# A two-layer graph network on one core: comparison and weighing operands moved to PSUM, the attention step reordered, scatters dealt out anew

## The chip, the cores and the metric

The kernel runs on one core of a Trainium2 chip. The core has TensorE (matrix products, into PSUM), VectorE and ScalarE (elementwise work on SBUF and PSUM), GpSimd (here it mostly issues indirect DMAs, which gather or scatter rows of DRAM by indices in SBUF) and SyncE (plain DMAs). PSUM has eight banks. The metric is the device time of one execution in microseconds (us); what counts is the median of several runs.

## The reference

There are 6250 tokens of 256 features, and a graph of 106250 edges over them (50000 random pairs in both directions and a loop at each node). What is computed, in order:

- Layer 0, a graph attention with 8 heads of 32: per head `h = x @ W`, per edge `logits = leaky_relu(s_dst[e0] + s_src[e1], 0.2)`, a softmax of these over all edges with the same destination `e0`, and `segment_sum(alpha * h[e1], e0)`.
- A lambda layer over all tokens, then a mixture of 8 experts (the best one per token, with a capacity).
- Layer 1, two graph convolutions, `segment_sum(h[src] * dinv[src] * dinv[dst], dst)`, on the same edges with self-loops added, then linear attention, and a feed-forward part for the better half of the tokens.

## The kernel before, in words

The kernel is a chain of phases. Each is a `Phase` with its own buffers and one block per engine, and the next begins when all engines are through. In this order: `rank_edges`, tables for the attention, the lambda layer (l0mix), `order_edges`, `attend`, routing, experts, the second graph's tables with the linear attention's sums (`graph_tables`), two convolutions, choosing, the feed-forward part.

**Sorting edges.** Both layers need the edges sorted by destination, in tiles of 128 slots: 928 tiles for graph 0 and 880 for graph 1. The edges stand in SBUF as 125 rows by 850 columns (`EP`, `ET`). `rank_edges` finds the slot of every edge. It counts by destination block (L435), and then for each of 49 blocks and both graphs (98 times) it marks the edges of a block (L453, `mark`), makes a running count with a scan whose first operand is a tile of ones (L458, `run`), and forms places (L464, `put`), which TensorE adds up (L501). At its end `OneHots` (L385 to L399) makes for each group of 5 columns (`GRP`) two one-hot tiles by comparing a ramp (0, 1, 2, ...) in SBUF with the edges' numbers, and TensorE counts degrees from them.

An edge reaches its slot in one of two ways. `scatter` (L506 to L510, the DMA at L509) sends one column by one indirect DMA of GpSimd, from two SBUF tiles (`row` and `slot`) to a table in DRAM. These columns are dealt over the phases by two tuples: `SENT0` for graph 0, whose entries are the column up to which ranking, the attention's tables (two entries), l0mix and `order_edges` send; and `SENT1` for graph 1 (`order_edges`, routing, experts, and the two blocks of `graph_tables`). Columns of graph 0 from `SENT0[-1]` on are not sent: in `order_edges` the class `Permute` (L651 on) places them, in groups of 5 columns, with one-hot tiles of VectorE (L667, L669) and matmuls into four PSUM banks (L684), so they are added there.

**order_edges (L707).** VectorE takes row numbers apart, runs the Permute, takes its sums out of PSUM (L758 to L762, `take_apart`, L789), and then adds what the table in DRAM has: SyncE reloads it (L749) after waiting for `16 * SENT0[-1]` scatter signals, TensorE turns it (L870), and VectorE copies it out (L794). Then each group of 1024 keys is ranked: 128 comparisons `less` of a 116x1024 tile of keys with one key of each row (L821), which TensorE adds up in two banks `ps_rank` (L881); 232 one-hot tiles `is_rank`, a ramp compared with ranks (L833), and a matmul for each that moves the payload into its place (L893). GpSimd meanwhile sends its columns of graph 0 first, then those of graph 1.

**attend (L1373).** 58 batches of 16 tiles (8 pairs, 4 groups of 4). GpSimd gathers the rows of the sources (256 values and 8 scores, L1419) into one of three tiles `got`, four at a time once TensorE has summed what was there (`summed`). For each batch VectorE makes `members` (one-hot tiles of destination against edge, L1552), the running maximum `run` (L1594), `logits` (L1577 to L1589, ready with `z_ok`), and `rescale`. ScalarE takes Exp of the logits (L1449) into the last 8 columns of `got`. `weigh(q, j)` (L1561) multiplies the 256 values of each row in a group by those 8 weights, read from the same tile. TensorE adds each pair of tiles into one of two PSUM banks `ps_sum` (L1507, `total`), and `add(q, j)` (L1545) adds a group's two pairs to the sums in SBUF and frees the banks (`added`). `peaks` (L1608 to L1626) and `ratio` (L1633 to L1637) prepare the maxima for the next batch from `flagged` (L1599 to L1602) and TensorE's `ps_max` (L1518). The step works on batch `q` and, for what comes first, on the next one, `ahead`. Its order on VectorE is written out by hand:

```
members(ahead) x4, add(q-1, 3), running(ahead), logits(q), rescale(q),
weigh 0, flagged(ahead), weigh 1, add 0, peaks(ahead), weigh 2, add 1,
ratio(ahead), weigh 3, add 2
```

Sums p0 and p1 belong to group 0, p2 and p3 to group 1, and so on; those of group 3 are added in the next step. The first `members` waits for all sums of the batch two steps back (`wait_past(dve, summed, (q - 1) * BP)`) and for the copies of the member tiles that ScalarE makes (`floats_ok`).

**graph_tables.** Its first block goes over 49 token tiles: GpSimd gathers one (L2018), then sends two columns of graph 1, and at the end 52 more (L2020, L2021); the second block sends the last 50.

## Time and profile before

| | us |
|---|---|
| median of three runs | 7063.56 (7058.53 to 7065.32) |
| profiled execution | 7088.25 |
| its span | 7086.5 |

| engine | busy us | share |
|---|---|---|
| TensorE, matmuls (PE) | 3679.7 | 52% |
| VectorE (DVE) | 3709.2 | 52% |
| ScalarE (ACT) | 827.1 | 12% |
| GpSimd (POOL) | 4680.1 | 66% |

| phase | from | to |
|---|---|---|
| ranking | 8.6 | 630.5 |
| attention's tables | 630.5 | 918.4 |
| l0mix | 918.4 | 987.5 |
| ordering | 987.5 | 1553.1 |
| attention | 1553.1 | 2973.0 |
| routing | 2973.0 | 3286.9 |
| experts | 3286.9 | 3759.1 |
| second graph's tables | 3759.1 | 4136.3 |

All later times are counted from the start of the span. A line of a group has the source line, the engine, the operation, the output and inputs by the program's names, the number of instructions, their busy time and the mean duration of one, and then the idle time of the engine ahead of them and what ended it. In a timeline the first two numbers are start and duration, and idle time ahead of a row stands in brackets. The mean granted clock of TensorE over the span is 0.671 of full speed.

### The profile page before, as it was taken

Reading aid. Unit: us, or ns where it says so; the run is one execution under the profiler, and the core shown is the slowest. Engines: PE = TensorE matmul, PEld = TensorE weight load, DVE = VectorE, ACT = ScalarE, POOL = GpSimd, SP = SyncE. Lnnn points to the kernel's source line nnn. Section 1 sums busy time; section 2 is a strip of 40 time slices with the busy share of each in tenths; the row PEclk is TensorE's granted clock in tenths of the full one; section 3 lists DMA queues with packets and bytes.
Section 4 is the critical chain, followed back from the end, with each engine's and each line's share of the span. In section 5 each row is a group of like instructions: output and inputs, shape, how many; then the busy total and the mean of one; then the engine's idle time right before and its main releaser. Section 6 shows DMA issues by size and latency. Waiting matters only on the chain. (4 is left out here: it accounts for less than half of the span.)

```text
span 7086.5 us, 75427 instructions
## 1 busy us (share of the span) xinstructions
PE 3679.7 (52%) x17639; PEld 2559.4 (36%) x17639; DVE 3709.2 (52%) x9882; ACT 827.1 (12%) x2279; POOL 4680.1 (66%) x4365
## 2 busy tenths in 40 slices
PE   3364988835666656443991373333332333333355
PEld 1133643224444444342661243333332333333233
DVE  9997469987777777741017742222223222222701
ACT  0001320002222222120110220000000000000110
POOL 0584777887777777576776647777775777777022
PEclk9875989557777777756996675555555555555577
DMA  1000110003333333502221101111113111112023
GB/s 46 1 1 11 34 37 3 1 24 98 91 92 91 92 92 91 91 1 79 73 72 32 23 8 25 25 25 25 25 26 28 24 25 25 25 25 24 6 66 88
DMA packets 259599, 296.30 MB, mean 42 GB/s; under 512 B 122794, under 2 KB 192742, under 8 KB 259414
## 3 DMA queue, kind: packets, MB, share of 16 engines
q0 software_dynamic: 157216, 209.78, 14.5%
q1 hardware_dynamic: 102198, 84.30, 3.9%
q8 instruction: 86, 1.41, 0.1%
q14 instruction: 99, 0.81, 0.0%
HBM read 243.86 MB, written 49.92 MB: 41 GB/s over the span
## 5 line engine op out<-in xcount | busy, mean ns | idle before, releaser
L509 POOL DMA_INDIRECT sorted<-row,slot x1455 | 1690.5, 1162 | 871.4 <-issue 462.7
L1318 POOL DMA_INDIRECT conv_got<-gcn_table,conv_slot x1760 | 1753.6, 996 | 663.7 <-issue 535.2
L1345 PE MATMUL conv_ps_sum<-conv_got,conv_member 128*128 128x64 f32 x3520 | 863.6, 427 | 1490.1 <-DMA conv_got<-gcn_table,conv_slot 1490.1
L1345 PEld LDWEIGHTS conv_ps_sum<-conv_got,conv_member 128*128 128x128 f32 x3520 | 783.6, 328 | 1570.2 <-issue 1548.7
L1360 DVE TENSOR_TENSOR work<-work,conv_ps_sum 128x64 f32 x1760 | 384.4, 218 | 1685.4 <-PE conv_ps_sum L1345 1559.1
L1419 POOL DMA_INDIRECT attend_got<-hs,other x928 | 1028.2, 1108 | 348.8 <-issue 269.5
L1507 PE MATMUL attend_ps_sum<-attend_got,attend_memberF 128*128 128x264 f32 x1856 | 664.7, 519 | 453.2 <-DVE attend_got L1561 246.8
L1507 PEld LDWEIGHTS attend_ps_sum<-attend_got,attend_memberF 128*128 128x128 f32 x1856 | 448.9, 254 | 615.7 <-DVE attend_got L1561 525.3
L1333 ACT COPY conv_slot<-other 128x4 int32 (+1 forms) x440 | 84.3, 193 | 2243.1 <-DMA conv_got<-gcn_table,conv_slot 2165.6
L1337 DVE TENSOR_TENSOR conv_member<-ramp,local 128x512 f32<-128x512 f32 x440 | 313.0, 712 | 0.1
L1561 DVE TENSOR_TENSOR attend_got<-attend_got 128x1024 f32<-128x1024 f32 x232 | 283.0, 1220 | 2.0
L1545 DVE TENSOR_TENSOR work<-work,attend_ps_sum 128x264 f32 x464 | 197.8, 426 | 140.9 <-PE attend_ps_sum L1507 107.1
L501 PE MATMUL rank_ps_slot<-rank_place,ident 125*125 125x512 f32 (+1 forms) x392 | 171.0, 560 | 133.8 <-DVE rank_place L464 133.7
L1932 PE MATMUL experts_ps_y<-experts_w,experts_hT 128*128 128x256 f32 (+1 forms) x1024 | 225.0, 380 | 0.8 <-ACT experts_hT L1946 0.8
L1923 PE MATMUL experts_ps_h<-experts_xT,experts_w 128*128 128x489 f32 x512 | 215.4, 579 | 1.4 <-DVE experts_xT L1956 1.4
L684 PE MATMUL order_ps_move<-order_perm_is_tile,order_perm_is_pos 125*128 125x512 f16 x980 | 203.0, 363 | 23.2 <-DVE order_perm_is_pos L669 21.5
L1552 DVE TENSOR_TENSOR attend_member<-ramp_b,local 128x512 bf16<-128x512 bf16 x232 | 147.6, 698 | 123.5 <-PE attend_ps_sum L1507 123.5
L2499 POOL DMA_INDIRECT finish_got<-chosen_out,source x49 | 47.9, 978 | 238.4 <-PEq L2492 223.8
L1932 PEld LDWEIGHTS experts_ps_y<-experts_w,experts_hT 128*128 128x128 f32 (+1 forms) x1024 | 188.4, 185 | 33.7 <-ACT experts_hT L1946 1.5
L360 PE MATMUL l_ps_turn<-ident,l_xn 128*128 128x128 f32 x196 | 42.2, 300 | 292.1 <-DVE l_xn L304 290.8
L458 DVE TENSOR_TENSOR_SCAN rank_upto<-rank_all_ones,rank_in_block 125x850 f32<-125x850 bf16 x98 | 188.3, 1922 | 0.1
L1816 POOL DMA_INDIRECT chosen_rows<-work,choose_place x49 | 53.7, 1095 | 184.9 <-DVE choose_place L2474 170.2
(519 smaller groups left out, 6136.5 us busy)
## 6 DMA issues: line engine op xcount, KB each, us to landing
conv_got<-gcn_table,conv_slot POOLq DMA_INDIRECT x1760, 2.4
sorted<-row,slot POOLq DMA_INDIRECT x1455, 2.2
experts_w<-in_L_ffn_w SPq DMA_DIRECT2D x16, 1024.0 KB
attend_got<-hs,other POOLq DMA_INDIRECT x928
X<-in_x SPq DMA_DIRECT2D x2, 6144.0 KB
expert_rows<-route_zero SPq DMA_DIRECT2D x1, 7808.0 KB, 26.2
hs<-l_rows SPq DMA_DIRECT2D x48, 132.0 KB
experts_x<-expert_rows SPq DMA_DIRECT2D x16, 384.0 KB
```

Source lines behind the costliest of these rows:

```text
L509: pool.indirect_dma_start(out=k.graph[n].slots, out_offset=bass.IndirectOffsetOnAxis(ap=k.slot[n][:, c:c + 1], axis=0), in_=k.row[n][:, c: ...
L684: last = self.nc.tensor.matmul(self.ps[q][h][:, 0:w], self.is_pos[b][:, j, q, :], self.is_tile[b][:, j, 512 * h:512 * h + w], start=(isins ...
L1318: pool.indirect_dma_start(out=self.got[b][:, j, :], out_offset=None, in_=self.table, in_offset=bass.IndirectOffsetOnAxis(ap=self.slot[b][: ...
L1337: return self.nc.vector.tensor_tensor(self.member[b][:, :, :], self.k.ramp[:, 0:P].unsqueeze(1).to_broadcast([P, TGRP, P]), self.graph.loc ...
L1345: last = self.nc.tensor.matmul(ps_sum[j][:, 0:self.width], self.member[b][:, j, :], self.got[b][:, j, :], start=True, stop=True)
L1360: self.nc.vector.tensor_tensor(into, into, ps_sum[j][:, 0:self.width], ALU.add).then_inc(self.adding, 1)
L1419: pool.indirect_dma_start(out=got[q % 3][:, t, :], out_offset=None, in_=k.hs, in_offset=bass.IndirectOffsetOnAxis(ap=g.other[:, q * BT + t ...
L1507: last = nc.tensor.matmul(ps_sum[p % 2][:, 0:ROW], memberF[j % 2][:, u * 2 + t, :], got[q % 3][:, j * TGRP + u * 2 + t, :], start=(t == 0) ...
L1545: v.tensor_tensor(into, into, ps_sum[p % 2][:, 0:ROW], ALU.add).then_inc(added, 1)
L1561: v.tensor_tensor(rows, rows, by, ALU.mult).then_inc(weighed, 1)
L1923: last = nc.tensor.matmul(ps_h[f % 2][:, 0:width], sw1[s][:, c, f * P:(f + 1) * P], xT[:, c, :], start=(c == 0), stop=(c == DC - 1))
L1932: last = nc.tensor.matmul(ps_y[m % 2][0:n, 0:D], hT[:, f, at:at + n], sw2[s][:, f, :], start=(f == 0), stop=(f == FC - 1))
```

## The change

- `SENT0` and `SENT1` are other tuples. Ranking sends 270 columns of graph 0 instead of 190, `order_edges` 135 instead of 155, and 185 columns instead of 245 are left to the Permute (37 groups instead of 49); the phases between send as many as before. Of graph 1, `order_edges` sends 250 instead of 120, routing and experts as many as before, the first block of `graph_tables` one per token tile and none at the end (49 instead of 150), the second 21 instead of 50.
- Operands in PSUM. Ranking has a bank `ps_ramp`, filled by two copies, one of the ramp and one of a column of ones: `OneHots` reads its ramp from there, and the scan its ones (by broadcast; the tile of ones and its memset go). In `order_edges` the 1024 keys are copied into two banks of the Permute (`key_ps2`) and `less` reads them there; the ramp is copied into a bank of `ps_rank` once the ranks are out of it, and `is_rank` reads it there.
- Attention. ScalarE takes Exp twice, first into a third part of the bank `ps_scan` (`ps_exp`), and `weigh` reads its weights from there; then into `got` as before, which TensorE's first sum of the batch waits for. `members` no longer waits for `summed`. The order is changed: each group's sums are added one weighing later.

```diff
-SENT0 = (190, 318, 400, 450, 605)
+SENT0 = (270, 398, 480, 530, 665)
-SENT1 = (120, 290, 650, 800, ET)
+SENT1 = (250, 420, 780, 829, ET)
...
-        self.nc.vector.tensor_tensor(self.is_hi[b][:, :, :], self.k.ramp_b[0:EP, 0:NB].unsqueeze(1).to_broadcast([EP, GRP, NB]),
+        self.nc.vector.tensor_tensor(self.is_hi[b][:, :, :], self.ramp[0:EP, 0:NB].unsqueeze(1).to_broadcast([EP, GRP, NB]),
...
-        work.all_ones = ph.sb("all_ones", [EP, ET], BF16)
+        work.all_ones = ps_ramp[0:EP, P:P + 1].to_broadcast([EP, ET])
...
-                v.memset(work.all_ones[:, :], 1.0)
+                v.tensor_copy(ps_ramp[:, 0:P], k.ramp[:, 0:P])
+                link(v.tensor_copy(ps_ramp[:, P:P + 1], k.ones[:, 0:1]))
...
-        ps_move = [[ph.ps(f"ps_move{q}_{h}", [P, 512]) for h in range(2)] for q in range(2)]
+        ps_moves = ph.ps("ps_move", [P, 4, 512])
+        ps_move = [[ps_moves[:, 2 * q + h, :] for h in range(2)] for q in range(2)]
+        key_ps2 = ps_moves[0:CT, 0:2, :].rearrange("p b (c e) -> p (b c) e", e=P)
...
+                link(v.tensor_copy(key_ps2, key))
                 for e in range(P):
                     wait_past(dve, less_used, e - 2)
-                    v.tensor_tensor(less[e % 3][:, :, :], key, key[:, :, e:e + 1].to_broadcast([CT, CH, P]), ALU.is_gt).then_inc(less_ok, 1)
+                    v.tensor_tensor(less[e % 3][:, :, :], key_ps2, key[:, :, e:e + 1].to_broadcast([CT, CH, P]), ALU.is_gt).then_inc(less_ok, 1)
...
                 last.then_inc(ranks_ok, 1)
+                dve.wait_ge(ranks_ok, 1)
+                link(v.tensor_copy(ps_rank[0][:, 0:P], k.ramp[:, 0:P]))
...
-                    v.tensor_tensor(is_rank[t % 3][:, :, :], k.ramp_h[:, 0:P].unsqueeze(1).to_broadcast([P, TGRP, P]),
+                    v.tensor_tensor(is_rank[t % 3][:, :, :], ps_rank[0][:, 0:P].unsqueeze(1).to_broadcast([P, TGRP, P]),
...
-        ps_fresh, ps_score = ps_scan[:, 0:P], ps_scan[:, P:2 * P]
+        ps_fresh, ps_score, ps_exp = (ps_scan[:, s * P:s * P + P] for s in range(3))
...
                         act.wait_ge(z_ok, q + 1)
+                        if ahead is not None:
+                            act.wait_ge(run_back, ahead + 1)
+                        nc.scalar.activation(ps_exp, z[:, :, :].rearrange("p t h -> p (t h)"), ACT.Exp).then_inc(exp_ok, 1)
                         nc.scalar.activation(got[q % 3][:, :, D:ROW], z[:, :, :], ACT.Exp).then_inc(exp_ok, 1)
...
                     def total(j):
+                        if j == 0:
+                            pe.wait_ge(exp_ok, 2 * q + 2)
...
-                        wait_past(dve, summed, (q - 1) * BP)
                         wait_past(dve, floats_ok, (q - 1) * GROUPS_IN)
...
-                        dve.wait_ge(exp_ok, q + 1)
+                        dve.wait_ge(exp_ok, 2 * q + 1)
...
-                    by = got[q % 3][:, j * TGRP:j * TGRP + TGRP, D:ROW].unsqueeze(3).to_broadcast([P, TGRP, HEADS, HD])
+                    by = ps_exp.rearrange("p (t h) -> p t h", h=HEADS)[:, j * TGRP:j * TGRP + TGRP, :].unsqueeze(3).to_broadcast(
+                        [P, TGRP, HEADS, HD])
...
                         weigh(q, 1)
+                        weigh(q, 2)
                         add(q, 0)
                     if ahead is not None:
                         peaks(ahead)
                     if q is not None:
-                        weigh(q, 2)
+                        weigh(q, 3)
                         add(q, 1)
                     if ahead is not None:
                         ratio(ahead)
                     if q is not None:
-                        weigh(q, 3)
                         add(q, 2)
...
-                    scatter(pool, k, 1, SENT1[2] + 2 * t, SENT1[2] + 2 * t + 2)
-                scatter(pool, k, 1, SENT1[2] + 2 * NB, SENT1[3])
+                    scatter(pool, k, 1, SENT1[2] + t, SENT1[2] + t + 1)
```

## Rows read from the trace of the kernel before

**Rows 1.** Table by stretch (ranking, ordering, attention): busy us of each engine.
```profile
8.60:630.50 621.90, 305.43 (x1268) 154.09 (x1268) 602.88 (x885) 0.00 (x0) 254.72 (x194) 0.81 0.05 14
987.50:1553.10 565.60, 419.53 (x2204) 176.91 (x2204) 539.21 (x1196) 0.00 (x0) 465.51 (x275) 0.69 0.02 2
1553.10:2973.00 1419.90, 841.40 (x5742) 607.75 (x5742) 1069.58 (x2960) 318.61 (x755) 1028.15 (x928) 0.77 0.37 89
```

**Rows 2.** GpSimd's groups in six stretches: l0mix, scan, one-hots, Permute, less, is_rank.
```profile
L509 POOL DMA_INDIRECT sorted<-row,slot x50 | 48.5, 970 | 23.3 <-issue 14.9 <-SPq L1258 8.4
L509 POOL DMA_INDIRECT sorted<-row,slot x79 | 120.0, 1520 | 26.8 <-issue 26.8
L509 POOL DMA_INDIRECT sorted<-row,slot x61 | 81.2, 1332 | 18.6 <-issue 18.6
L509 POOL DMA_INDIRECT sorted<-row,slot x147 | 165.4, 1125 | 47.5 <-issue 47.5
L509 POOL DMA_INDIRECT sorted<-row,slot x65 | 126.6, 1947 | 19.8 <-issue 19.8
L509 POOL DMA_INDIRECT sorted<-row,slot x23 | 131.1, 5699 | 9.7 <-issue 9.7
```

**Rows 3.** Timeline of the ranking: start, duration, engine, operation [idle before].
```profile
406.75 2.81 POOL L509 DMA_INDIRECT sorted<-row,slot  x1 [0.30 <-issue]
406.86 1.92 DVE L458 TENSOR_TENSOR_SCAN rank_upto<-rank_all_ones,rank_in_block 125x850 f32<-125x850 bf16 x1
546.09 1.49 POOL L509 DMA_INDIRECT sorted<-row,slot  x1 [0.31 <-issue]
```

**Rows 4.** Ordering: two groups of VectorE, then one line's view, then timeline.
```profile
L821 DVE TENSOR_TENSOR order_less<-work 116x1024 bf16<-116x1024 f32 x128 | 145.4, 1221 | 0.0
L833 DVE TENSOR_TENSOR order_is_rank<-ramp_h,order_rankT 128x512 f16<-128x512 f16 x232 | 139.8, 684 | 0.0
L789 DVE TENSOR_TENSOR work<-work,order_ps_move x2: 580/633/686, 1215.8 to 1216.4; 128x512 f32<-128x512 f32 x1, 128x416 f32<-128x416 f32 x1
1215.78 1.19 DVE L789 TENSOR_TENSOR work<-work,order_ps_move 128x512 f32<-128x512 f32 x2
1436.59 98.16 POOL L509 DMA_INDIRECT sorted<-row,slot  x1 [2.99 <-issue]
```

**Rows 5.** Timeline of the ordering around the reload.
```profile
1210.90 0.97 POOL L509 DMA_INDIRECT sorted<-row,slot  x1 [0.30 <-issue]
1213.06 0.28 SPq L749 DMA_DIRECT2D work<-sorted  x1
1222.86 0.47 DVE L794 CAST order_whole_i<-order_ps_turn 128x116 int32<-128x116 f32 x2 [5.89 <-PE order_ps_turn L870]
```

**Rows 6.** Timelines of one batch of attention: VectorE, TensorE, GpSimd, ScalarE.
```profile
2215.81 2.55 DVE L1552 TENSOR_TENSOR attend_member<-ramp_b,local 128x512 bf16<-128x512 bf16 x4 [2.25 <-PE attend_ps_sum L1507]
2228.35 0.43 DVE L1545 TENSOR_TENSOR work<-work,attend_ps_sum 128x264 f32 x1 [1.44 <-PE attend_ps_sum L1507]
2232.14 1.22 DVE L1561 TENSOR_TENSOR attend_got<-attend_got 128x1024 f32<-128x1024 f32 x1
2239.70 0.69 DVE L1552 TENSOR_TENSOR attend_member<-ramp_b,local 128x512 bf16<-128x512 bf16 x1 [2.25 <-PE attend_ps_sum L1507]
2233.84 2.79 PE L1507 MATMUL attend_ps_sum<-attend_got,attend_memberF 128*128 128x264 f32 x8 [3.36 <-DVE work L1545]
2236.96 2.71 PE L1507 MATMUL attend_ps_sum<-attend_got,attend_memberF 128*128 128x264 f32 x8 [0.33 <-DVE work L1545]
2228.48 0.95 POOL L1419 DMA_INDIRECT attend_got<-hs,other  x1 [1.45 <-PE attend_ps_sum L1507]
2232.26 1.92 POOL L1419 DMA_INDIRECT attend_got<-hs,other  x1 [0.30 <-issue]
2222.62 0.31 ACT L1449 ACTIVATE attend_got<-attend_z 128x128 f32<-128x128 f32 x1 [4.11 <-DVE attend_z L1589]
```

**Rows 7.** GpSimd's fetches in the second graph's tables: mean ns | idle before, releasers.
```profile
L2018 POOL DMA_INDIRECT l_got<-expert_out,source x49 | 48.4, 987 | 48.7 <-DVE l_ind L2048 42.4 <-POOLq L160 5.1 <-issue 1.2
```

More of the change, by code:

```diff
@@ L385, with __init__ @@
 class OneHots:
-    def __init__(self, nc, k, ph, name, hi, lo):
-        self.nc, self.k, self.hi, self.lo = nc, k, hi, lo
+    def __init__(self, nc, k, ph, name, hi, lo, ramp):
+        self.nc, self.k, self.hi, self.lo, self.ramp = nc, k, hi, lo, ramp
         self.is_hi = [ph.sb(f"{name}_is_hi{b}", [EP, GRP, NB], BF16) for b in range(2)]
@@ L396, in make @@
         cols = bass.ds(g * GRP, GRP)
-        self.nc.vector.tensor_tensor(self.is_hi[b][:, :, :], self.k.ramp_b[0:EP, 0:NB].unsqueeze(1).to_broadcast([EP, GRP, NB]),
+        self.nc.vector.tensor_tensor(self.is_hi[b][:, :, :], self.ramp[0:EP, 0:NB].unsqueeze(1).to_broadcast([EP, GRP, NB]),
                                      self.hi[:, cols].unsqueeze(2).to_broadcast([EP, GRP, NB]), ALU.is_equal)
-        return self.nc.vector.tensor_tensor(self.is_lo[b][:, :, :], self.k.ramp_b[0:EP, 0:P].unsqueeze(1).to_broadcast([EP, GRP, P]),
+        return self.nc.vector.tensor_tensor(self.is_lo[b][:, :, :], self.ramp[0:EP, 0:P].unsqueeze(1).to_broadcast([EP, GRP, P]),
                                             self.lo[:, cols].unsqueeze(2).to_broadcast([EP, GRP, P]), ALU.is_equal)
@@ L457, in run @@
             wait_past(dve, self.place_ok, b - 1)
-            v.tensor_tensor_scan(w.upto[b % 2][:, :], w.all_ones[:, :], w.in_block[b % 3][:, :], 0.0,
+            v.tensor_tensor_scan(w.upto[b % 2][:, :], w.all_ones, w.in_block[b % 3][:, :], 0.0,
                                  ALU.mult, ALU.add).then_inc(self.upto_ok, 1)
@@ L521, in rank_edges @@
         free = ph.sb("free", [P, max(TILES) // 4])
-        hots = OneHots(nc, k, ph, "by_dst", hi[1][:, :], lo[:, :])
+        ps_ramp = ph.ps("ps_ramp", [P, 512])
+        hots = OneHots(nc, k, ph, "by_dst", hi[1][:, :], lo[:, :], ps_ramp)
         work = Buffers()
```

## The prediction, made before the changed kernel ran

> **What bounds the kernel now.** I read the table by stretch first [rows 1], because the phases end in a barrier over all engines and so each lasts as long as its slowest engine. Three things are to be seen there. Ranking is VectorE's: 602.88 us busy of 621.90, with GpSimd at 254.72. Ordering is VectorE's too (539.21 of 565.60), but GpSimd is close behind (465.51 for 275 scatters). In attention nobody is full: VectorE 1069.58 and GpSimd 1028.15 of 1419.90, TensorE's granted clock 0.77 between its two levels. There the wait that ends last has to be found in one batch.
>
> Next I read the groups of GpSimd's scatters by stretch [rows 2]. A scatter takes 0.970 us where nothing hinders it (x50) and then 0.30 us to the next issue: a period of 1.27. The same instruction has a mean of 1.520 during the scan loop (x79), 1.332 during the counting by one-hots (x61), 1.125 during the Permute (x147), 1.947 during the comparisons `less` (x65) and 5.699 during `is_rank` (x23). The timeline says why: a scatter issued at 406.75 takes 2.81 us beside the scan that starts 0.11 us after it and runs 1.92 [rows 3]. One scatter beside the back-to-back `is_rank` lasted 98.16 us [rows 4]. All these VectorE instructions have two SBUF operands. In attention the fetch at 2232.26 takes 1.92 beside a weighing (two SBUF operands), but the fetch at 2228.48 takes 0.95 though it starts inside an addition that reads one operand from PSUM [rows 6]. So a PSUM operand frees GpSimd, and VectorE itself pays nothing for being in the way.
>
> Then one batch of attention [rows 6]. From one `members` to the next it takes 23.89 us (2215.81 to 2239.70). VectorE idles twice in it: 1.44 us before the addition at 2228.35, and 2.25 us before the next `members`, both for `ps_sum` from TensorE. Through the second wait TensorE works on the last two sums of tile pairs, p6 and p7 (2.71 us from 2236.96); p4 and p5 before them took 2.79 from 2233.84.
>
> **Part by part.**
>
> *PSUM operands, price on VectorE.* Concerned are 98 scans, 340 one-hot instructions (850/5 groups of two), 128 `less`, 232 `is_rank` and 232 weighings: 1030. A 128x512 instruction with a PSUM operand (L789) took 686 ns, its sister from SBUF 684 on average [rows 4]: no price. From below, a gain is excluded, since none of them is stalled today: 232 `is_rank` fill their stretch at 139.8/232 = 0.602 each. From above: the 0.082 us by which successive instructions overlap (0.684 - 0.602) might be lost, which is 1030 x 0.082 = 84 us. The two L789 lasted 1.19 together against 580 + 686 singly, so they do overlap by 0.076. I take +4 ns, 4 us in all.
> By the Trainium skill, "VectorE: DVE Perf Modes", section "The TRN2 errata", the fixed part is 120 cycles for a PSUM source against 58 from SBUF. As an estimate this is 65 ns on each of the 1030, 67 us, and the forecast's sum would be 126 us of gain where it is 193. L789 speaks against it here.
>
> *Ranking: 80 scatters more (190 to 270).* The last of the 190 starts at 546.09 [rows 3], VectorE ends near 628. At today's pace 80 more at 1.636 (61 of them in 99.8 us, rows 2) would end at 678, 50 us late. With `ramp` in PSUM the 61 go at 1.27, which saves 22 us; the scan no longer holds a scatter for its 1.92 us, but `put` (1.10, two SBUF operands) still can, so I keep two scatters per loop of 3.125 us, which is 93 instead of 79 in the 145 us of the loop and 18 us better. 547.6 - 22 - 18 + 80 x 1.27 = 609, hidden with 19 us to spare; 627 without the second gain. VectorE loses a memset and gains two small copies with a wait: +1 us with the 4 ns. Bounds 0 and +51 (no relief at all).
>
> *Ordering.* The Permute loses 12 of 49 groups at 211.3/49 = 4.31 (its stretch holds 245 columns), 51.7 us. But VectorE then waits at L794 for the reload, which SP issues once the sent columns have landed [rows 5]: the 155th scatter starts at 1210.90, SP follows at 1213.06, L794 at 1222.86 after 5.89 idle. This wait becomes the bound. Twenty of the 155 scatters go, at 1.448 (212.9/147 beside the Permute, rows 2), 29 us; of the 135 some 18 run behind the shorter Permute, with VectorE idle, at 1.27, 3 us more. So the last lands about 32 us earlier, at 1180. SP at 1181, L794 9.8 later, 1191: 31 us gained and not 52. Against it stand the copy of 1024 keys into PSUM, 1.1 (the `less` of that size goes at 1.135), the copy of `ramp` with its wait on `ranks_ok`, 1.0, the links and the 4 ns on 360 instructions, together 3.5. Net -27; bounds -31 (copies hidden in waits) and -20.
> GpSimd has 250 columns of the second graph after this instead of 120: from 1180 at 1.28, 1500, against VectorE's end near 1523. Hidden, 20 us of cover. If PSUM gives no relief: some 20 until `less`, 65 beside it (2.24 each), 77 beside `is_rank` (1.80), and 88 behind VectorE's end at 1.27, about 90 us late.
>
> *Attention.* In one batch, from `members` [rows 6]: nothing changes before the second weighing ends (10.4). The third now runs in the idle 1.44 us ahead of 2228.35 (10.3 to 11.5), the addition keeps its time and `peaks` ends at 16.3 as before. There the fourth weighing takes the place of the third; the additions follow at 17.5 and 18.1, `ratio` at 18.9, and the additions of the third group at 19.45 and, once TensorE has the sum, 20.2. Here `members` of the next batch can start: 20.55. Gone are 1.22 of weighing, its following 0.1, and the 2.25 wait on `summed`, which is dropped; late next is TensorE. Its p5 ends at 20.8 in this batch (2233.84 + 2.79), or some 0.9 sooner if its half of those 2.79 us runs at twice the clock; and behind p6 and p7 stand the look-ups and the running maximum, which VectorE needs early in the next batch, and which can hold it by up to 1.25 (an estimate: 2.71 at half speed less the 1.4 at full). So 20.55 to 22.6. GpSimd, freed from the weighings, needs 16 x (0.95 + 0.30) = 20.1, with its other delays 20.45. I take 21.0, since 0.77 in rows 1 is nearer the high level than the low one: 56 steady batches x 2.89 = -162. The first Exp, into PSUM, stands where the only one stands now (6.81 to 7.12), and the first weighing needs just that; the second ends at 7.4 and is needed by TensorE's first sum alone, which waits for that weighing until 8.5. The cover is 1.1 us; without it 0.31 a batch, 18 us. For the `members` wait that goes, what remains is the one on `floats_ok`, long met. The `added` wait in front of TensorE's sums stays, and nothing new is queued behind it.
>
> *Second graph's tables.* 101 scatters go from the first block and 29 from the second. GpSimd waited there 42.4 us for VectorE in 49 fetches [rows 7], so VectorE is the later one, and only what the scatters cost its own instructions comes back: -5, bounds 0 and -15. Routing (170) and experts (360) scatter as many as before; the convolutions are not touched.
>
> Sum: 1 - 27 - 162 - 5 = -193. The profiled execution took 7088.25 us (span 7086.5), 24.7 over the median of 7063.56, and the sum is made against it: 6895. Taken off the median it is **6871**.
>
> **The rivals.**
> *A. TensorE or GpSimd holds attention* at 22 to 23 us. For it: the clock of 0.77, and GpSimd's 1.108 mean + 0.30, 22.5 us for 16 fetches, if weighings still delay it. Against it: the undelayed 2228.48. At 22.5, 56 x 1.39 = 78 instead of 162: 6955.
> *B. A PSUM operand costs the overlap*, 84 us: again 6955. Against it, L789.
> *C. Attention falls to GpSimd's floor* of 20.4: 195 instead of 162, and about 6835 with the other lower bounds in part. For it: VectorE's own work ends at 20.55.
> *D. The slower side: a PSUM operand does not free GpSimd*, because the delay hangs on the instruction's length and not on where its operand lies. The longest PSUM reader in these rows takes 0.69 (L789); none is as long as `less` or a scan. Then ranking is +51 and ordering -27 + 90 = +63, both with GpSimd last, attention stays at 22.5 (-78), tables -5: +31, 7095. It decides from the point where GpSimd's pace in ranking and ordering stays above some 1.5 us a scatter, as its cover is 19 and 20 us. A second scatter held like the one of 98.16 us would do the same to ordering alone.
>
> **How the numbers follow.** Forecast with its own range 6840 to 6905: 0.60; A and B together 0.20; C 0.10; D 0.10. What a measurement can tell from no change is 0.2%, 14 us. A mixture of D with a smaller gain lies within it: 0.04, taken from D and A. Faster 0.87, same 0.04, slower 0.09. The range goes from C's 6822 (floor, -31, -15, 0 is -241) over A and B to 6985, where part of ranking's lateness is added to A.
>
> **What would show it.** Right: scatters and fetches of 0.97 beside `less`, `is_rank` and weighings; the last scatter of ranking near 609, before VectorE's end; L794 idle some 25 us until SP's reload; a batch of about 21 us without idle time ahead of `members`. Wrong: scatter means above 1.3 in ordering, a phase that ends on L509, a batch above 22, or `less` longer than 1.14 a piece.

## The result, and the profile after

The changed kernel takes 6885.44 us (median of four runs, 6872.56 to 6888.07) against 7061.05 for the kernel before in the same session: a ratio of 0.9749, 95% interval 0.9732 to 0.9766, 176 us less. Forecast were 6871, and 6822 to 6985 as the range. The profiled execution took 6888.07 us, its span 6886.4.

| phase (us) | before, first profile | before, second profile | after | forecast of the difference |
|---|---|---|---|---|
| ranking | 621.9 | 622.4 | 628.6 | +1 |
| ordering | 565.6 | 564.9 | 535.5 | -27 |
| attention | 1419.9 | 1420.2 | 1276.3 | -162 |
| second graph's tables | 377.2 | 376.6 | 371.9 | -5 |
| the two convolutions | 2324.5 | 2303.1 | 2291.6 | 0 |
| all other phases | 1776.7 | 1774.8 | 1782.2 | 0 |
| sum | 7085.8 | 7062.0 | 6886.1 | -193 |

The second profile of the kernel before was taken later, as the last experiment. No experiment asks for the 5.5 to 7.4 us by which all other phases are longer. The phase bounds come from the first and last instruction of each phase in the traces.

The table by stretch of the changed kernel, with the columns and the order of [rows 1]:

```profile
8.50:637.20 628.70, 305.07 (x1268) 154.05 (x1268) 608.87 (x886) 0.00 (x0) 300.06 (x274) 0.81 0.05 13
995.20:1530.70 535.50, 369.02 (x1964) 154.08 (x1964) 491.50 (x1018) 0.00 (x0) 394.79 (x385) 0.65 0.02 2
1530.70:2806.90 1276.20, 779.46 (x5742) 603.51 (x5742) 1062.88 (x2960) 330.60 (x813) 902.26 (x928) 0.79 0.42 99
```

VectorE's work in ordering fell from 539.21 to 491.50 us, but the phase only by 30: it has idle time now. GpSimd has 385 scatters in it where it had 275, and is busy for 394.79 us where it was for 465.51. In attention VectorE is as busy as it was (1062.88 against 1069.58), and the phase is 143.6 us shorter: idle time went, not work.

GpSimd's scatters by stretch, to be held against the last five of [rows 2], in the same order (scan, one-hots, Permute, `less`, `is_rank`):

```profile
L509 POOL DMA_INDIRECT sorted<-row,slot x88 | 116.6, 1325 | 29.5 <-issue 29.5
L509 POOL DMA_INDIRECT sorted<-row,slot x121 | 117.0, 967 | 39.6 <-issue 39.6
L509 POOL DMA_INDIRECT sorted<-row,slot x108 | 123.0, 1139 | 32.9 <-issue 32.9
L509 POOL DMA_INDIRECT sorted<-row,slot x112 | 108.2, 966 | 36.8 <-issue 36.8
L509 POOL DMA_INDIRECT sorted<-row,slot x105 | 101.5, 966 | 34.7 <-issue 34.7
```

Beside the one-hots, `less` and `is_rank` a scatter takes 0.967, 0.966 and 0.966 us now, as if nothing ran; beside the Permute, whose instructions are as they were, 1.139 (1.125 before). Beside the scan loop it is 1.325: better than 1.520, not free.

VectorE's two groups of ordering, against the first two of [rows 4]; both have a PSUM operand now:

```profile
L826 DVE TENSOR_TENSOR order_less<-order_ps_move,work 116x1024 bf16<-116x1024 f32 x128 | 144.9, 1207 | 0.0
L840 DVE TENSOR_TENSOR order_is_rank<-order_ps_rank,order_rankT 128x512 f16<-128x512 f32 x232 | 138.8, 673 | 0.0
```

They are 1.207 us for 1.221 and 0.673 for 0.684. Means of single instructions differ by up to 9 ns between profiles of one kernel, so the whole groups are the better measure: 144.9 us for 145.4 and 138.8 for 139.8. Reading PSUM cost VectorE nothing here.

The reload in ordering, against [rows 5]; the brackets give the idle time ahead:

```profile
1191.21 0.28 SPq L753 DMA_DIRECT2D work<-sorted  x1
1200.89 0.46 DVE L798 CAST order_whole_i<-order_ps_turn 128x116 int32<-128x116 f32 x2 [27.60 <-PE order_ps_turn L877]
```

VectorE sits idle for 27.60 us until the reloaded table has been turned, where it was 5.89.

A short and a long batch of attention, VectorE's rows and then TensorE's sums, as in [rows 6]. The short one, 1718.55 to 1739.01:

```profile
1718.55 2.49 DVE L1563 TENSOR_TENSOR attend_member<-ramp_b,local 128x512 bf16<-128x512 bf16 x4
1731.04 0.43 DVE L1557 TENSOR_TENSOR work<-work,attend_ps_sum 128x264 f32 x1 [0.71 <-PE attend_ps_sum L1519]
1738.66 0.43 DVE L1557 TENSOR_TENSOR work<-work,attend_ps_sum 128x264 f32 x1 [0.21 <-PE attend_ps_sum L1519]
1739.01 0.68 DVE L1563 TENSOR_TENSOR attend_member<-ramp_b,local 128x512 bf16<-128x512 bf16 x1
1736.46 4.16 PE L1519 MATMUL attend_ps_sum<-attend_got,attend_memberF 128*128 128x264 f32 x16 [3.20 <-DVE work L1557]
```

The long one, 2440.22 to 2462.55:

```profile
2440.22 2.54 DVE L1563 TENSOR_TENSOR attend_member<-ramp_b,local 128x512 bf16<-128x512 bf16 x4
2460.60 0.43 DVE L1557 TENSOR_TENSOR work<-work,attend_ps_sum 128x264 f32 x1 [0.70 <-PE attend_ps_sum L1519]
2462.20 0.43 DVE L1557 TENSOR_TENSOR work<-work,attend_ps_sum 128x264 f32 x1 [1.17 <-PE attend_ps_sum L1519]
2462.55 0.69 DVE L1563 TENSOR_TENSOR attend_member<-ramp_b,local 128x512 bf16<-128x512 bf16 x1
2458.35 4.82 PE L1519 MATMUL attend_ps_sum<-attend_got,attend_memberF 128*128 128x264 f32 x13 [2.38 <-DVE work L1557]
```

In the short batch (20.46 us) the idle time before the second sum is 0.71 us and before p5 0.21, and there is none ahead of `members`. In the long one (22.33) the additions of p4 and p5 wait 0.70 and 1.17 us, for sums of which 13 records already take 4.82 us, where 16 took 4.16 in the short one. The mean granted clock was 0.75 in this batch and 0.83 in the short one. Of the 54 batches from the third on (the last one, of 25.2 us, left out), 18 take under 20.7 us and 22 over 21.5; their mean is 21.22.

Short and long batches differ in TensorE's clock where p4 and p5 are due. These are the two batches from 14 to 21 us after their first `members`, with the columns of [rows 1]: busy us of TensorE, its weight loads, VectorE, ScalarE and GpSimd, then the granted clock.

```profile
1732.55:1739.55 7.00, 3.68 (x16) 2.56 (x15) 5.89 (x20) 1.01 (x3) 5.48 (x6) 1.00 0.39 107
2454.22:2461.22 7.00, 4.62 (x13) 3.35 (x13) 5.21 (x19) 1.01 (x3) 5.45 (x6) 0.74 0.41 107
```

The granted clock is 1.00 in the short batch, the higher of TensorE's two levels throughout, and 0.74 in the long one. Over all 54 batches it is the same: the 23 with 1.00 in this stretch take 20.44 to 20.87 us, and the 31 with less (0.73 to 0.91) take 20.94 to 22.38.

### The profile page after: what moved, and what is told of

The parts are those of the page before. It is cut to its first block and busy times, and to the rows that moved or that the text cites. A ratio compares the mean times of both kernels' runs of the same rounds, so it can differ in the third digit from the quotient of the medians.

```text
span 6886.4 us, 74725 instructions
## 1 busy us (share of the span) xinstructions
PE 3567.3 (52%) x17399; PEld 2532.3 (37%) x17399; DVE 3656.3 (53%) x9705; ACT 838.9 (12%) x2337; POOL 4367.4 (63%) x4425
## 5 line engine op out<-in xcount | busy, mean ns | idle before, releaser
L1325 POOL DMA_INDIRECT conv_got<-gcn_table,conv_slot x1760 | 1721.8, 978 | 695.4 <-issue 535.5
L509 POOL DMA_INDIRECT sorted<-row,slot x1515 | 1535.8, 1014 | 904.6 <-issue 494.2
L1426 POOL DMA_INDIRECT attend_got<-hs,other x928 | 902.3, 972 | 330.5 <-issue 262.3
L1519 PE MATMUL attend_ps_sum<-attend_got,attend_memberF 128*128 128x264 f32 x1856 | 629.3, 501 | 432.9 <-DVE attend_got L1573 237.0
L1573 DVE TENSOR_TENSOR attend_got<-attend_got,attend_ps_scan 128x1024 f32<-128x1024 f32 x232 | 277.1, 1215 | 2.0
L1557 DVE TENSOR_TENSOR work<-work,attend_ps_sum 128x264 f32 x464 | 197.9, 427 | 116.7 <-PE attend_ps_sum L1519 88.7
L458 DVE TENSOR_TENSOR_SCAN rank_upto<-rank_ps_ramp,rank_in_block 125x850 f32<-125x850 f32 x98 | 188.1, 1919 | 0.1
L1968 DVE COPY experts_xT<-experts_ps_x 128x489 f32<-128x489 f32 x32 | 19.9, 663 | 299.7 <-PE experts_ps_x L1926 299.7
L1434 ACT CAST attend_memberF<-attend_member 128x512 f32<-128x512 bf16 x232 | 137.7, 617 | 303.7 <-PE attend_ps_sum L1519 303.7
```

Source lines behind the costliest of these rows:

```text
L458: v.tensor_tensor_scan(w.upto[b % 2][:, :], w.all_ones, w.in_block[b % 3][:, :], 0.0, ALU.mult, ALU.add).then_inc(self.upto_ok, 1)
L509: pool.indirect_dma_start(out=k.graph[n].slots, out_offset=bass.IndirectOffsetOnAxis(ap=k.slot[n][:, c:c + 1], axis=0), in_=k.row[n][:, c: ...
L1325: pool.indirect_dma_start(out=self.got[b][:, j, :], out_offset=None, in_=self.table, in_offset=bass.IndirectOffsetOnAxis(ap=self.slot[b][: ...
L1426: pool.indirect_dma_start(out=got[q % 3][:, t, :], out_offset=None, in_=k.hs, in_offset=bass.IndirectOffsetOnAxis(ap=g.other[:, q * BT + t ...
L1519: last = nc.tensor.matmul(ps_sum[p % 2][:, 0:ROW], memberF[j % 2][:, u * 2 + t, :], got[q % 3][:, j * TGRP + u * 2 + t, :], start=(t == 0) ...
L1557: v.tensor_tensor(into, into, ps_sum[p % 2][:, 0:ROW], ALU.add).then_inc(added, 1)
```

## The experiments

In the runs below, "ratio" is the time over that of the kernel before on the same chip. A phase is read from one profile of each run.

**1. The dealing alone.** The edit: only the columns are dealt anew.

```diff
-SENT0 = (190, 318, 400, 450, 605)
+SENT0 = (270, 398, 480, 530, 665)
-SENT1 = (120, 290, 650, 800, ET)
+SENT1 = (250, 420, 780, 829, ET)
...
-                    scatter(pool, k, 1, SENT1[2] + 2 * t, SENT1[2] + 2 * t + 2)
-                scatter(pool, k, 1, SENT1[2] + 2 * NB, SENT1[3])
+                    scatter(pool, k, 1, SENT1[2] + t, SENT1[2] + t + 1)
```

> The kernel before with the new dealing of columns alone (both SENT tuples, one scatter per token tile); no operand in PSUM, attention as before. Theory (the dealing is only worth something because PSUM operands free GpSimd): ranking 622 to about 680 us with its last scatter at the end of the phase, ordering about 628 instead of 566 with GpSimd last, attention unchanged at 1420, tables -5; in all about +115, 7176. Rival (the dealing pays by itself, since both phases are VectorE's): ranking 622, ordering 538, in all about -35, 7026.

Measured: ratio 1.0234 (1.0218 to 1.0249), 7249.09 us. By itself this part makes the kernel 2.3% slower. The table by stretch, ranking and ordering, and one row of GpSimd's timeline in ordering:

```profile
8.50:670.80 662.30, 305.25 (x1268) 154.29 (x1268) 603.02 (x885) 0.00 (x0) 346.83 (x274) 0.79 0.05 13
1027.80:1723.20 695.40, 370.65 (x1964) 154.61 (x1964) 488.74 (x1016) 0.00 (x0) 566.64 (x385) 0.61 0.02 1
```
```profile
1445.92 98.16 POOL L509 DMA_INDIRECT sorted<-row,slot  x1 [2.99 <-issue]
```

Ranking takes 662.3 us (680 expected) and ordering 695.4 (628 expected), both with a scatter last, though VectorE's work in ordering (488.74) is as short as in the changed kernel. The expectation for ordering lacked the scatter that is held for 98.16 us beside `is_rank`, to the hundredth what [rows 4] show, and again behind an idle time of 2.99. It ends 0.8 us after the last `is_rank`, so all scatters behind it come after VectorE's stretch. All four profiles with that operand in SBUF (before, twice, and runs 1 and 3) have such a scatter, 96.4 to 98.2 us long; of the ten with it in PSUM none has a scatter over 3.3 us.

**2. The PSUM operands of ranking and ordering alone.** The edits to `OneHots`, `run`, `less` and `is_rank`; old dealing, old attention.

> The kernel before with the PSUM operands of ranking and ordering alone; old dealing, attention as before. Theory: scatters fall to 0.97 us beside less, is_rank and the one-hots, but both phases stay VectorE's, so nothing is gained: ranking +3 to +7 (one-hots 13 ns longer each, marks longer while scatters run), ordering +3; in all +5 to +10, 7070. Rival (VectorE is relieved too when its second operand comes from PSUM): 360 instructions of ordering and 438 of ranking each shorter, -5 to -15 in all.

Measured: ratio 0.9999 (0.9990 to 1.0009). GpSimd's group beside `less` in this run:

```profile
L509 POOL DMA_INDIRECT sorted<-row,slot x104 | 101.8, 979 | 34.4 <-issue 34.4
```

104 scatters pass where 65 did, ordering's last scatter is over after 381.5 us instead of 555.5, and the phases last 564.4 (ordering, 565.6 before) and 628.7 (ranking, 621.9 before): relief for an engine that does not end last, as expected. The one-hots, expected 13 ns longer each, are not (0.392 and 0.802 us, 0.397 and 0.806 before). Parts 1 and 2 are worth +2.3% and nothing, together 30 us less of ordering. It is the sum that has to be forecast, not the parts.

**3. Attention alone.** All edits to `attend`, nothing else.

> The kernel before with the change of attention alone; ranking, ordering and dealing as before. Theory: attention about 1276 us as with the whole change, all other phases as before: about -144, 6917. Whether the convolutions (1157 and 1167 us in the profile before, 1140 and 1152 after) have anything to do with the change: theory says no, they scatter between executions whatever the kernel, so here either may come; rival says they are short only where the second graph is scattered anew, so they stay at 1157 and 1167 here.

Measured: ratio 0.9774 (0.9759 to 0.9789), 6920.49 us. Attention took 1261.4 us in its profile (1276 expected), ranking and ordering were as before (622.4 and 564.6). The convolutions took 2305.5 without any new dealing.

**4. A better balance.** From the changed kernel:

```diff
-SENT0 = (270, 398, 480, 530, 665)
+SENT0 = (280, 408, 490, 540, 660)
```

> The changed kernel with SENT0 = (280, 408, 490, 540, 660): ten more columns in ranking, fifteen fewer in ordering, one more Permute group. Theory (ordering waits 28.7 us for the reload, which hangs on the last scatter of graph 0): the reload comes about 20 us earlier, VectorE's work of one group 4.3 later, so the wait falls to a few us and ordering to about 515 from 535.5; ranking stays VectorE's at 629 with its last scatter at about 626; in all about -20, 6865. Rival: ranking's scatters run past VectorE's end and give back 10 us or more, so -5 to -10.

Measured: ratio 0.9699 (0.9675 to 0.9722), against 0.9749 (0.9732 to 0.9766) for the changed kernel: faster than both. VectorE's wait for the reload in ordering (us in total, times, longest), after 28.7 in the changed kernel:

```profile
DVE order_whole_i L798 <- PE order_ps_turn L877: 5.1, 4, 4.0
```

Ordering takes 515.7 us, 19.8 less, as expected. Ranking takes 629.8 with the last scatter at 624.7. Attention took 1247.5 in this profile, with the same instructions as in the changed kernel, and these 28.8 us are not shown to be the edit's; ordering's 19.8 are. By the split made above, 47 of its 54 batches have the clock at 1.00 where p4 and p5 are due, 23 in the changed kernel's profile. Why TensorE was granted it more often here stays open.

**5. Weights from SBUF.** From the changed kernel, the new order and no wait, but:

```diff
-                        dve.wait_ge(exp_ok, 2 * q + 1)
+                        dve.wait_ge(exp_ok, 2 * q + 2)
...
-                    by = ps_exp.rearrange("p (t h) -> p t h", h=HEADS)[:, j * TGRP:j * TGRP + TGRP, :].unsqueeze(3).to_broadcast(
-                        [P, TGRP, HEADS, HD])
+                    by = got[q % 3][:, j * TGRP:j * TGRP + TGRP, D:ROW].unsqueeze(3).to_broadcast([P, TGRP, HEADS, HD])
```

> The changed kernel, but the weighing reads its weights from got in SBUF again (both Exps stay, new order stays, no wait of members). Theory: a weighing with two SBUF operands holds a fetch for about 0.6 us again, four times a batch, so GpSimd needs 16 x 1.41 = 22.5 us a batch and becomes the bound: attention about 1350 us instead of 1248 to 1276, a mean fetch of 1.10 instead of 0.972. Rival (order and wait are all that mattered, GpSimd has room): attention unchanged.

Measured: ratio 0.9864 (0.9847 to 0.9880); attention 1347.7 us, batches of 22.46 on average. GpSimd's fetches in attention, in the changed kernel and then in this one:

```profile
L1426 POOL DMA_INDIRECT attend_got<-hs,other x928 | 902.3, 972 | 330.5 <-issue 262.3 <-PE attend_ps_sum L1519 52.5 <-SPq L1417 15.6
```
```profile
L1426 POOL DMA_INDIRECT attend_got<-hs,other x928 | 1009.8, 1088 | 298.8 <-issue 277.3 <-SPq L1417 16.3 <-PE attend_ps_sum L1519 5.2
```

With a mean of 1.088 and 0.30 to the next issue, 16 fetches take 22.2 us, and the wait for TensorE's sums has shrunk from 52.5 us to 5.2: GpSimd is the bound. The first weighing of a batch has to wait for the second Exp here, 13.0 us over the whole phase, on an engine that isn't the bound.

**6. The wait put back.**

```diff
                     if j == 0:
+                        wait_past(dve, summed, (q - 1) * BP)
```

> The changed kernel with the wait of members for summed put back. Theory: members waits for p7, which can start only when p5 has been added (20.1 us into the batch) and takes 0.9 to 1.8: batches of 21.5 to 23 instead of 20.5 to 22.3, attention +40 to +90. Rival (the wait is met by the time VectorE comes to it, since the sums come earlier in the new order): unchanged.

Measured: ratio 0.9903 (0.9885 to 0.9922); attention 1379.3 us, batches of 23.20. The group of `members` in this run:

```profile
L1564 DVE TENSOR_TENSOR attend_member<-ramp_b,local 128x512 bf16<-128x512 bf16 x232 | 147.5, 698 | 99.7 <-PE attend_ps_sum L1519 99.7
```

It waits 99.7 us for sums; in the changed kernel the same group waits for nothing, and attention is 103 us shorter. The expectation (+40 to +90) was too small, and the batches, 22.1 to 23.7 us, are longer than expected.

**7. The old order**, with weights from PSUM and without the wait.

```diff
                         weigh(q, 1)
-                        weigh(q, 2)
                         add(q, 0)
...
-                        weigh(q, 3)
+                        weigh(q, 2)
                         add(q, 1)
...
+                        weigh(q, 3)
                         add(q, 2)
```

> The changed kernel with the old order of weighings and additions, but weights from PSUM and without the wait of members. Theory: the third weighing no longer fills the idle time before the second sum is added, so VectorE's chain is 1.2 us longer: batches of 21.7 us at best and less sensitive to TensorE, attention +40 to +75. Rival (only the wait and GpSimd's fetches mattered): unchanged.

Measured: ratio 0.9801 (0.9785 to 0.9817); attention 1309.3 us, batches of 21.84 on average, none under 20.7. That is +33 on the changed kernel's profile, a little under what was expected; the old order's shortest batches are 21.2. VectorE's wait for TensorE's sums in attention (us in total, times, longest), in the changed kernel and then in this one:

```profile
DVE work L1557 <- PE attend_ps_sum L1519: 88.7, 130, 1.3
DVE work L1557 <- PE attend_ps_sum L1519: 119.2, 154, 1.8
```

The old order's cost is in this wait: 30.5 us more of it.

**8. Half the sums.** From the changed kernel, TensorE sums only the first tile of each pair; the second tile's edges are left out of the result.

```diff
-                            for t in range(2):
+                            for t in range(1):
...
-                                                        got[q % 3][:, j * TGRP + u * 2 + t, :], start=(t == 0), stop=(t == 1))
+                                                        got[q % 3][:, j * TGRP + u * 2 + t, :], start=True, stop=True)
```

> The changed kernel with only the first of each pair's two tiles summed by TensorE (the second tile's edges are left out). Theory: batches above 20.5 us are those in which TensorE runs at its low clock when the sums p4 and p5 are due; with half the work they are never late, so nearly all batches take 20.46 and attention falls to about 1235 us. Rival (the long batches come from GpSimd or from VectorE's waits on something else): the same mixture of 20.5 to 22.3 as before, 1248 to 1276.

Measured: ratio 0.9737 (0.9720 to 0.9753); attention 1244.7 us. The table by stretch, attention:

```profile
1531.40:2776.20 1244.80, 674.36 (x4814) 470.37 (x4814) 1063.99 (x2960) 335.43 (x813) 904.59 (x928) 0.57 0.43 102
```

TensorE's clock fell to 0.57 as it had less to do, and yet 42 batches take under 20.7 us and 3 over 21.5 (18 and 22 in the changed kernel). The time alone settles nothing: the ratio's interval holds the changed kernel's 0.9749, and run 4 with all its sums has a profile with 44 short batches and 5 long ones. The waits do settle it. First VectorE's for the sums, to be held against the 88.7 us above, then ScalarE's for GpSimd's fetches, in the changed kernel and in this run:

```profile
DVE work L1557 <- PE attend_ps_sum L1519: 16.6, 57, 0.9
```
```profile
ACT attend_scores L1440 <- DMA attend_got<-hs,other: 602.1, 11, 562.9
ACT attend_scores L1440 <- DMA attend_got<-hs,other: 769.4, 58, 562.1
```

With half the work the sums are no longer late, though the clock is lower: 16.6 us of waiting instead of 88.7. So a low clock alone doesn't make a batch long; sums have to be late at it, as the theory has it. What is late now is something else: ScalarE waits for GpSimd's fetches to land in all 58 batches, where it did in 11 (the longest wait is idle time from before the phase), and VectorE waits ahead of the running maximum 41 times instead of 12. At 0.975 us and 0.28 to the next issue 16 fetches take 20.1 us by themselves; the mean batch is 20.63. How much of the rest is the fetches and how much the low clock isn't shown.

**9. One operand undone.** From the changed kernel, `less` reads `key` instead of `key_ps2`; the copy stays.

> The changed kernel with one operand undone: less reads its keys from SBUF again (the copy into PSUM stays). Theory: scatters beside the 128 comparisons take 1.97 us again instead of 0.97, some 65 pass there instead of 114, and the 50 that are left over run behind VectorE's end: ordering about 585 us instead of 535.5, with GpSimd last and VectorE's work no longer than now. Rival (GpSimd has the room, or the length of less is what counts): ordering unchanged.

Measured, in a single profiled execution: ordering 585.9 us, the last scatter after 583.4, VectorE through after 535.3. GpSimd's group beside `less`:

```profile
L509 POOL DMA_INDIRECT sorted<-row,slot x65 | 126.5, 1947 | 19.8 <-issue 19.8
```

A single `less` takes 1.213 us here, 1.207 in the changed kernel. GpSimd's group is that of [rows 2] to the nanosecond in its mean, 65 scatters of 1.947, where the changed kernel has 112 of 0.966 (the fourth of its stretches above). One operand in SBUF costs 50 us here, none of them on VectorE.

**10. The scan's ones in SBUF again.** From the changed kernel, `all_ones` is a tile with its memset as before.

> The changed kernel with the scan's ones in SBUF again. Theory (in the changed kernel two scatters per loop run through, one of them ends on the next mark and holds it 0.17 us, 46 times): scatters wait for the scan again, marks are back at 0.36 us and the loop at 3.125 us instead of 3.29, VectorE is through 8 us earlier, and the last scatter about 18 us later, at 627 to 630, so the phase is no shorter: 622 to 632. Rival (the marks are slow because the scan before them reads PSUM, scatters or not): the same for the marks, but they would be at 0.53 in the first half of the loop too, where no scatter runs.

Measured, in a single profiled execution: ranking 625.6 us, VectorE through after 620.4 (628.2 in the changed kernel), the last scatter after 621.5 (611.5). The marks of the second half of the loop (while scatters run) here:

```profile
L453 DVE TENSOR_SCALAR rank_in_block<-rank_hi 125x850 bf16<-125x850 bf16 x49 | 17.8, 362 | 0.0
```

So the marks are slow only where scatters run beside a scan that reads PSUM. VectorE's end comes 7.8 us earlier, as expected, and GpSimd's last scatter is now the later one. It came 10 us later instead of the 18 expected, so the phase keeps 3.0 us of the gain.

**11. An addition moved again.** On the balanced kernel, p5 is added behind the first `members` of the next batch (a new last argument of `add` picks which of a group's two sums it adds):

```diff
+                        if j == 0 and q is not None and q:
+                            add(q - 1, 2, (1,))
...
-                        add(q, 2)
+                        add(q, 2, (0,))
```

> The kernel of the balance run (SENT0 = 280, 408, 490, 540, 660) with the addition of p5 moved behind the first members of the next batch. Theory: where TensorE is at its low clock, p5 is up to 1.2 us late; 0.69 us of members now run in that wait, so batches of 21 to 22.3 get up to 0.7 shorter and those of 20.46 stay (GpSimd's 20.1 and VectorE's own work are the floor): attention 5 to 20 us shorter, about 6850. Rival: p7 can start only 0.7 us later, the look-ups and the running maximum slip behind it and VectorE waits there instead: no change or slower by up to 20 us.

Measured: ratio 0.9699 (0.9686 to 0.9713), the balanced kernel's own. Attention was 1258.4 us in the profile, with batches down to 20.1, but only 28 under 20.7 where the balanced kernel had 44. The rival's result, and its reason can be seen. VectorE's wait ahead of the running maximum, in the balanced kernel and then here:

```profile
DVE attend_run L1606 <- ACT attend_freshF L1443: 30.0, 7, 9.7
DVE attend_run L1606 <- ACT attend_freshF L1443: 43.4, 19, 9.7
```

It waits there 19 times where it did 7 times. Whether that alone makes the 11 us by which attention is longer, or the clock in these executions too, stays open.

**12. The kernel before once more.**

> The kernel before once more, for the spread of the phases that the change does not touch. Theory: the convolutions' times (2324.5 us together in the first profile, 2291.6 after) scatter between executions of any kernel by some 30 us, so here they may come anywhere from 2290 to 2325; ranking, ordering and attention as in the first profile within 2 us. Rival: the convolutions stay at 2320 to 2325 and their shortening belongs to the change.

Measured, in a single profiled execution: 7064.48 us. Ranking, ordering and attention are within 0.7 us of the first profile, the convolutions 21.4 us shorter (2303.1). In the other experiments' profiles they lie between 2293.4 (run 2) and 2325.2 (run 9), whatever was changed.

## Why the prediction was right, step by step

*The mechanism* is shown. The delay of a scatter hangs on where VectorE's second operand lies: undone for one instruction at a time it returns, to the same figure in run 9 (1.947 us) and nearly so in run 5 (1.088, and 1.108 before). In run 9 `less` is 6 ns longer than in the changed kernel, so it isn't the length that does it. Rival D is dead, but its price was real: it is run 1, which is what the change would have been, in ranking and ordering, without the relief, with +40 and +130 us where +51 and +63 had been said. What its sum left out in ordering is a scatter held to the end of `is_rank`, which the prediction named only as a further danger and which came in all four profiles. Rival B is dead as well: 128 `less` fill 144.9 us and 232 `is_rank` 138.8, so no overlap is lost, and single ones take 1.207 and 0.673 us, not longer than from SBUF. By the Trainium skill ("VectorE: DVE Perf Modes", section "The TRN2 errata") each of these should have cost some 65 ns more, an estimate; no run here shows any of it.

*Ordering*, -27 forecast, -30 measured. The reload was issued at 1191.21, 196.0 us into the phase; 1181 had been said with the phase 8 us earlier, so this is right to 3 us. L794 (now L798) comes 29.7 us earlier in its phase, 31 had been said. The 3.5 us for copies and links did not show: from there to the phase's end it is 330.2 us before and 329.8 after. GpSimd ended 14 us before VectorE, where 20 had been said.

*Attention*, -162 forecast, -143.6 measured in the profile. The term was sized with a batch of 21.0 us; it was 21.22 in this profile, and 20.92 and 20.63 in runs 3 and 4. The 21.0 was picked between 20.55 and 22.6 because the clock's mean of 0.77 lay a little nearer to the higher level; that it came so close is in part luck. (16 x (0.95 + 0.30) is 20.0 and not 20.1, which changes nothing.) The same code took 1276.3, 1261.4 (run 3), 1247.5 (run 4), 1266.9 (run 9) and 1275.1 us (run 10), a mean of 1265.4, 154 below before. The kernel before took 1418.6 to 1420.2 in four profiles. So the step was right, and what was missed is a new spread: with the wait gone, the length of a batch depends on whether TensorE is at its high clock when p4 and p5 are due. In these five profiles 31, 17, 7, 23 and 29 of the 54 batches have it lower in that stretch; they take 20.93 to 23.02 us and all others 20.42 to 20.89, and attention is the longer the more of them there are. So rival C's floor of 20.4 and rival A's 22 to 23 are both met, in different batches of one execution. That the sums are the cause is shown by run 8, where the waits for them go; why TensorE is granted the higher clock in one batch and not in the next is not shown. Each of the three edits is needed: put back alone, they cost 71 (weights), 103 (wait) and 33 us (order) against the changed kernel's profile, 207 together for a gain of 144, 11 us more each against the mean of the five, and by the ratios 1.2, 1.5 and 0.5%. With the old weights GpSimd is the bound, with the old wait VectorE stands 99.7 us in it, and with the old order it waits 30.5 us more for sums.

*Ranking*, +1 forecast, +6.7 measured: here the working failed. The last scatter was said to land at 609 and did at 620.0 (611.5 into the phase), 17 us ahead of VectorE's end, which had moved too: the scatters stayed hidden. They are later in part because 88 and not 93 passed in the 145 us of the loop, whose turns are longer. The step that failed is the loop of 3.125 us, taken as fixed: the marks (L453) were held to be untouched. One turn of the scan loop of the changed kernel, GpSimd and VectorE:

```profile
365.22 0.97 POOL L509 DMA_INDIRECT sorted<-row,slot  x1 [0.30 <-issue]
365.83 0.54 DVE L453 TENSOR_SCALAR rank_in_block<-rank_hi 125x850 bf16<-125x850 bf16 x1
366.29 1.08 DVE L464 SCALAR_TENSOR_TENSOR rank_place<-rank_upto,rank_off,rank_in_block 125x850 f32<-125x850 f32 x1
366.49 1.72 POOL L509 DMA_INDIRECT sorted<-row,slot  x1 [0.30 <-issue]
367.30 1.91 DVE L458 TENSOR_TENSOR_SCAN rank_upto<-rank_ps_ramp,rank_in_block 125x850 f32<-125x850 f32 x1
```

Two scatters run per turn. The one that begins beside the scan takes 0.97 now and ends in the next mark; the other waits out `put` (two SBUF operands), 1.72. The marks in the first half of the loop, where no scatter runs, and in the second:

```profile
L453 DVE TENSOR_SCALAR rank_in_block<-rank_hi 125x850 bf16<-125x850 bf16 x49 | 17.8, 363 | 0.0
L453 DVE TENSOR_SCALAR rank_in_block<-rank_hi 125x850 bf16<-125x850 bf16 x49 | 25.7, 524 | 0.0
```

0.363 and 0.524 us: a turn of the loop takes 3.29 us instead of 3.125, and the 46 turns with a slow mark make some 8 us. In [rows 3] the scatter was still held by the scan when the mark was over. Run 10 puts the scan back and the marks are at 0.362 in the second half too. So freeing GpSimd turned its delay around: VectorE was never held by a scatter in this loop before, and is now. Run 2 has the same 628.7 us with 190 scatters, so it is the operand and not the new dealing that did it. The sentence that VectorE pays nothing for being in the way held for what the trace of before could show, no further.

*The tables* gave -5.3 where -5 had been said.

*The convolutions*, 33 us between the first two profiles, were no part of the forecast and are none of the change: run 12 has 21 us of it without any edit. The forecast was made from a profiled execution 24.7 us over its median and taken off the median; this is where those 24.7 us were. Against the second profile the phases account for 176 us, which is the difference of the medians.

## What to carry to other kernels

Where an engine is held by another's operand reads, moving one operand cost a copy here and nothing in the instruction that reads it, though the freed engine may then be in the other's way, as at the marks. The gain is only what that engine can then be given to do, so relief and new dealing are to be forecast and made together. When a wait goes, look in the same batch for what is late next, and put each part back alone: parts that are each "worth nothing" may all be needed. After such a change, look once more for the wait that has become the longest (here the reload, 28.7 us, which a shift of ten columns to ranking and five to the Permute brought down to 5.1).

## What the runs showed of the hardware

- An indirect DMA of GpSimd beside VectorE instructions with two SBUF operands that follow each other every 0.602 us (`is_rank`) was held for 96.4 to 98.2 us in four profiles of three programs, until some 0.8 us after the series had ended. With one operand in PSUM none was, in ten. Beside `less` from SBUF, one every 1.135 us, a scatter takes 1.947 us and isn't held to the end.
- It goes both ways: with a scatter of 0.97 us ending in them, 46 of 49 marks, instructions with one SBUF tile, are longer, 0.524 us in the mean where they take 0.363 without one.
- An operand in PSUM did not make VectorE's instructions longer beyond what profiles scatter: `less` has means of 1.205 to 1.211 us in nine profiles with one operand there and of 1.212 to 1.221 in five from SBUF, the narrower one-hots of ranking 0.392 to 0.411 in ten and 0.397 to 0.402 in four.
